# Head normalisation and rotary addition on GpSimd in a three-part transformer block

## The diff under test

Three things change in attention. GpSimd multiplies the transposed head outputs with the inverse sums, in the second head of each group before that head's mask; VectorE keeps the transposition out of PSUM and the reciprocal (`invert`). GpSimd adds the two rotary products, in steps 3 and 4 ahead of the mask; VectorE keeps the two multiplications. VectorE transposes back in the fourth head of a group instead of the third (`hq in (1, 3)`).

```diff
+                def add_rotary(b, s, first):
+                    bank, before = pj(b, (U_QR, U_KR)[s])
+                    if not first:
+                        pool.wait_ge(rot_parted, N_ROT * b)
+                    pool.wait_ge(pj_free[bank], before + 1)
+                    pool.nop(nofuse=True)
+                    nc.gpsimd.tensor_tensor(rot[:, s, :], turned[:, 0, :], turned[:, 1, :], ALU.add).then_inc(rot_ready, 1)
+                def normalise(b, g, first=False):
+                    half = g % 2
+                    pool.wait_ge(norm_step, 2 * (NG * b + g) + 1)
+                    pool.nop(nofuse=True)
+                    if not half and not (first and g == 0):
+                        pool.wait_ge(on_ready, 2 * b + g // 2)
+                        pool.nop(nofuse=True)
+                    nc.gpsimd.tensor_tensor(on_T[:, :, half * HD:(half + 1) * HD], o_T[:, :, 0:HD],
+                                            inv_sum[:].unsqueeze(2).broadcast_to([P, T // 32, HD]),
+                                            ALU.mult).then_inc(norm_step, 1)
...
                     for s in range(NH):
...
+                        if s % GH == 1 and not (first and s == 1):
+                            if s == 1:
+                                normalise(b - 1, NG - 1)
+                            else:
+                                normalise(b, s // GH - 1, first)
+                        if rest and s in (3, 4):
+                            add_rotary(b + 1, s - 3, False)
                         mask(b, s)
...
-                    if not first:
-                        dve.wait_ge(rot_parted, N_ROT * b)
                     if not (first and s == 0):
                         dve.wait_ge(rot_ready, 2 * b + s)
...
-                    dve.wait_ge(pj_free[bank], before + 1)
-                    nc.vector.tensor_tensor(rot[:, s, :], turned[:, 0, :], turned[:, 1, :], ALU.add).then_inc(rot_ready, 1)
...
-                def normalise(b, g, first=False):
-                    step = 2 * (NG * b + g)
-                    half = g % 2
+                def invert(b, g):
                     dve.wait_ge(o_free, o_weighed(b, g) + 1)
                     nc.vector.reciprocal(inv_sum[:], o_T[:, :, HD]).then_inc(norm_step, 1)
-                    dve.wait_ge(norm_step, step + 1)
-                    if not half and not (first and g == 0):
-                        dve.wait_ge(on_ready, 2 * b + g // 2)
-                    nc.vector.tensor_tensor(on_T[:, :, half * HD:(half + 1) * HD], o_T[:, :, 0:HD],
-                                            inv_sum[:].unsqueeze(2).broadcast_to([P, T // 32, HD]),
-                                            ALU.mult).then_inc(norm_step, 1)
...
-                        if hq in (1, 2) and not (first and g == 0):
+                        if hq in (1, 3) and not (first and g == 0):
                             at, start = ((b, g - 1), first) if g else ((b - 1, NG - 1), False)
                             if hq == 1:
-                                todo += [lambda: untangle(*at, start), lambda: normalise(*at, start)]
+                                todo += [lambda: untangle(*at, start), lambda: invert(*at)]
                             elif at[1] % 2:
                                 todo += [lambda: turn_back(*at)]
                         if rest:
                             for u in STEP_UNITS.get(s - 1, ()):
                                 if u in (U_QR, U_KR):
                                     todo.append(lambda u=u: rotate(b + 1, (U_QR, U_KR).index(u), False))
```

More of the change, by code:

```diff
@@ L1037, in _ @@
                 for s in range(2):
+                    add_rotary(0, s, True)
                     part_rotary(0, s)
@@ L1047, in _ @@
                 body(NB - 1, False, 0)
+                normalise(NB - 1, NG - 1)
             @block.vector
@@ L1224, in _ @@
                 untangle(NB - 1, NG - 1)
-                normalise(NB - 1, NG - 1)
+                invert(NB - 1, NG - 1)
                 turn_back(NB - 1, NG - 1)
```

## The computation

```python
x = x + 0.5 * ffn(layernorm(x))          # top-1 of 8 experts
x = x + attention(layernorm(x))          # the part that is changed
x = x + 0.5 * ffn(layernorm(x))

# attention: x is 16 x 512 x 256, 16 heads of 16, rotary part of 32, float32
c_kv   = x @ W_kv_down
k_rope = rotary(c_kv @ W_k_rope); q_rope = rotary(x @ W_q_rope)
k, v   = c_kv @ W_k_up, c_kv @ W_v_up;  q = x @ W_q
scores = (q k^T + q_rope k_rope^T) / sqrt(48), causal
attn   = softmax(scores) @ v
return attn @ W_o
```

## Where the time went without the edit

| | before |
|---|---|
| time, median of 3 runs (lowest, highest) | 1640.8 us (1634.83, 1644.9) |
| profiled execution: time, span | 1639.71 us, 1638.0 us |
| mean granted TensorE clock | 0.95 of full speed |
| busy: PE, DVE, ACT, POOL | 83%, 67%, 49%, 44% of the span |
| in attention, 600 to 800 us: PE, DVE, ACT, POOL busy | 181.39, 134.72, 92.60, 74.86 us of 200 |

### Profiler output for the unedited kernel

One profiled execution on the slowest core, in us unless ns is written; L12 is line 12 of the kernel. 1 busy time (PEld: TensorE's weight loads), 2 busy tenths in 40 slices (PEclk: granted clock), 3 DMA queues, 4 the chain that ended last, 5 costly groups with the idle time before them and its releaser, 6 DMA issues. The chain is left out here.

```text
span 1638.0 us, 35507 instructions
## 1 busy us (share of the span) xinstructions
PE 1357.5 (83%) x9216; PEld 813.5 (50%) x9217; DVE 1101.2 (67%) x3148; ACT 799.8 (49%) x1731; POOL 715.3 (44%) x1155
## 2 busy tenths in 40 slices
PE   6885993489889989898999998989898994886795
PEld 4663671244445445454454454544544552664574
DVE  6996882465766767667667676676675652898685
ACT  5883661144444445444444454444444452776463
POOL 3774772233424334333343343333432422567475
PEclk9997996699999999999999999999999997998898
DMA  5444651534426345354363453543634522343563
GB/s 189 142 150 139 189 180 35 135 101 114 129 80 169 94 109 151 109 126 122 84 167 100 106 151 106 129 122 84 167 90 103 152 56 68 114 146 124 151 189 108
DMA packets 150806, 203.94 MB, mean 125 GB/s; under 512 B 19898, under 2 KB 125906, under 8 KB 150610
## 3 DMA queue, kind: packets, MB, share of 16 engines
q1 hardware_dynamic: 121170, 117.91, 24.8%
q0 software_dynamic: 28416, 84.19, 19.7%
q10 hardware_dynamic: 1152, 1.07, 0.2%
HBM read 82.71 MB, written 72.13 MB: 95 GB/s over the span
## 5 line engine op out<-in xcount | busy, mean ns | idle before, releaser
L1276 ACT ACTIVATE at_probs<-bank 128x512 f32<-128x512 f32 (+1 forms) x768 | 381.7, 524 | 316.4 <-PE bank L1383 303.1
L1012 POOL TENSOR_SCALAR_AFFINE_SELECT at_probs<-at_probs 128x256 f32<-128x256 f32 x512 | 201.8, 419 | 492.4 <-ACT at_probs L1276 491.5
L1381 PE MATMUL bank<-at_qs,at_ks_hi 97*128 97x512 f16 (+3 forms) x1024 | 309.2, 302 | 23.1 <-ACT at_probs L1276 20.8
L1366 PE MATMUL bank<-at_ks_hi,at_qs 96*128 96x128 f16 (+3 forms) x1024 | 277.1, 304 | 39.4 <-DMA at_ks_hi<-scratch_k_hi 23.8
L1383 PE MATMUL bank<-at_qs,at_ks_lo 96*128 96x512 f16 (+3 forms) x1024 | 281.3, 300 | 0.0
L1115 DVE TENSOR_REDUCE at_nmax<-bank 128x2 f32<-128x512 f32 x128 | 87.7, 686 | 173.3 <-PE bank L1368 173.3
L1368 PE MATMUL bank<-at_maskq,identb 128*128 128x128 bf16 x1024 | 202.3, 223 | 0.0
L1120 DVE TENSOR_REDUCE at_nmax<-bank 128x1 f32<-128x512 f32 x256 | 163.0, 676 | 23.1 <-PE bank L1368 22.6
L697 PE MATMUL bank<-ffn_we,f_sxT 128*128 x576 | 160.9, 404 | 9.9 <-issue 9.0
L1381 PEld LDWEIGHTS bank<-at_qs,at_ks_hi 97*128 97x128 f16 x1024 | 100.2, 98 | 130.8 <-ACT at_probs L1276 53.9
L300 POOL DMA_INDIRECT routed<-f_rows,f_row_i x128 | 126.6, 989 | 68.8 <-DVE f_row_i L523 36.4
(11 more groups left out here) (142 smaller groups left out, 2266.6 us busy)
## 6 DMA issues: line engine op xcount, KB each, us to landing
f_srow<-routed SPq DMA_DIRECT2D x144, 130.0 KB, 2.2
at_qs<-at_rot_q POOLq DMA_DIRECT2D x64, 256.0 KB, 4.0
at_ks_hi<-at_rot_k_hi POOLq DMA_DIRECT2D x64, 256.0 KB, 5.0
at_ks_lo<-at_rot_k_lo POOLq DMA_DIRECT2D x64, 256.0 KB, 5.6
f_x<-in_x SPq DMA_DIRECT2D x16, 512.0 KB, 4.0
at_x<-x SPq DMA_DIRECT2D x16, 512.0 KB, 5.3
scratch_q<-at_q SPq DMA_DIRECT2D x16, 512.0 KB, 2.8
scratch_k_hi<-at_k_hi SPq DMA_DIRECT2D x32, 256.0 KB, 2.4
```

The source lines that it names most:

```text
L1012: nc.gpsimd.affine_select(out=tiles, in_=tiles, compare_op=ALU.is_ge, fill=0.0, base=0, pattern=[[0, 2], [1, P]], channel_multiplier=-1).t ...
L1276: nc.scalar.activation(probs[:, g % 2, hq, at:at + n], SC[(h + j) % 2][:, 0:n], ACT.Exp, scale=SCALE).then_inc(probs_ready, 1)
L1366: nc.tensor.matmul(out[:, k * n:(k + 1) * n], qs[0:KC, slot, i * P:(i + 1) * P], ks_hi[0:KC, slot, 0:n], start=True, stop=False)
L1381: nc.tensor.matmul(bank[:, at:at + n], ks_hi[:, slot, keys], qs[:, slot, kt * P:T], start=True, stop=False)
```

## A guess before measuring

The prediction took TensorE to bound attention, with only its waits on VectorE movable: 24 us gained against 20 us lost and about 2 us for the longer chain, nearly nothing, so 1639 us, range 1620 to 1660.

## Timing with the edit

Run time went up by 0.89%.

| | before | after |
|---|---|---|
| time, median of 6 runs (lowest, highest) | 1641.66 us (1634.83, 1644.9) | 1655.57 us (1649.92, 1660.55) |
| ratio to before, 95% interval | | 1.0089 (1.006 to 1.0119) |
| profiled execution: time, span | 1639.71, 1638.0 us | 1660.55, 1658.8 us |
| mean granted TensorE clock | 0.95 | 0.935 |

What follows compares the result with a forecast made beforehand.

Steps and rivals of the forecast that it cites:

- That the change can move only TensorE's waits on VectorE: Attention: TensorE is busy nine tenths of the window; only its waits of about 1.5, 1.2 and 0.8 us a sequence can move.
- The gain, forecast at 1.5 us a sequence, 24 us in all: Last three groups of a sequence: multiplications leave VectorE's reductions, so TensorE waits about 1.5 us less, 24 us over 16 sequences.
- The wait before the maxima's scores: TensorE's wait on VectorE in attention, about 0.8 us a sequence, most of it counted as gained.
- the wait before the transposition of the maxima: TensorE's wait on VectorE in attention, about 1.2 us a sequence, two thirds counted as gained.
- GpSimd had room for its new work: Attention: GpSimd idles over half of the window; its addition, about 1.15 us, ends before ScalarE asks for it.
- The allowance of 2 us for the longer chain at start and end: Start and end of the work: the longer chain costs about 2 us in all.
- The loss, forecast at 1.3 us a sequence: Step 3: transposition back ahead of the query's rotation adds about 1.3 us to TensorE's 1.5 us wait, 20 us over 15 sequences.
- The way to the other side, that GpSimd's work delays VectorE or the masks: Attention: GpSimd's longer work removes the gain, only the later rotation counts, 1660 us; slower by over 1% had chance 0.25.

## Review

### Why the prediction was wrong

**The main cause.** The change does two things that nearly cancel. Moving the multiplications and additions to GpSimd gains 22 us (1618.94 us with the whole change but the rotation ahead of the transposition back, against 1640.94 before; the later place of the transposition is in that run too, and what it does by itself behind the rotation was not measured). Moving the transposition back into the fourth head of a group costs 36 us (1676.76 us with that alone), because in step 3 of a sequence it stands ahead of the rotation that frees the PSUM bank which TensorE waits for. In the changed kernel that place costs 36.6 us (1655.57 less 1618.94). Of these, 21 are the clock: with the wait left as long, but filled with ten unused products on TensorE, the kernel took 1634.62 us against 1655.57. The other 16 us (1634.62 less 1618.94) are the wait itself; by TensorE's rows it grew by 16.7 us.

**That the change can move only TensorE's waits on VectorE.** This step failed. The waits do count: 16 us of the loss are the longer wait itself. But the change also moved TensorE's clock, which the forecast put at nothing, and that was 21 us: ten unused products put into the wait gave them back, with VectorE's work left as it was.

**The gain, forecast at 1.5 us a sequence, 24 us in all.** Near in size, 22 us, but made up otherwise and so in part luck. The wait before the maxima's scores went from 12.8 us over 15 sequences to nothing; the wait before the transposition of the maxima, of which two thirds were counted as gained, went only from 19.0 to 15.7 us with the rotation put first, or 14.6 in the kernel after. That is 16 us. The other 6 are TensorE's products: from the first key projection to the last TensorE was busy 827.3 us with the rotation put first, against 833.6 before. About 3 of them are the clock, by an estimate (half of the time at half clock, 3 us in place of 10); the rest stays open, and so does the share of the additions in the 22 us. GpSimd had room for its new work: the additions took 1.26 us (about 1.15 forecast) and the multiplications 0.62 us each, and ScalarE didn't wait for the additions. The allowance of 2 us for the longer chain at start and end fits, but isn't shown: outside the stretch from the first key projection to the last the profiled execution took 1.7 us more than before, and executions of one kernel differ by more than that.

**The loss, forecast at 1.3 us a sequence.** The mechanism of the wait was right, and its size nearly so: it grew from 22.7 to 39.4 us, 1.2 us at 14 of the 15 waits, against 20 us forecast. The difference is small: the transposition and the reduction take 1.20 us from start to start, not 1.3, and the first of the 15 waits didn't grow. Here the sum failed. It took the wait as TensorE's only loss, and left out that the clock falls at it. The wait of 1.5 us before had let the clock fall in 1 of 15 sequences; that of 2.7 us did so in 12 of 14, and the products behind it then ran at half speed. The query projection, four products that took 1.98 us at full clock, took 3.78 us. Time at half clock in attention went from 10 to 68 us. The term left out was worth 21 us, more than the 20 that the forecast gave to the whole loss, and it turned 0.4% faster (1634.62 us, with the wait filled) into 0.9% slower.

The page named TensorE: Matmul & The Clock Gate of the Trainium skill, in its section HAM oscillation — how this bites in real kernels, describes this pattern for waits on DMA: a repeated wait lets the clock throttle, what follows starts cold every time, and the penalty is half of the throttled time. This case agrees in kind, for waits on VectorE and at 12 of 14 of them. By that rule the 58 us more at half clock would cost 29 us, an estimate; the run with the wait filled gives 21, and that decides.

**The way to the other side, that GpSimd's work delays VectorE or the masks.** Refuted as the cause: all of that work stayed in the run with the rotation put first, which is 22 us faster than before. The forecast named 1660 us for this way, and 1655.57 us lies near it by coincidence: there the gain was to stay away and the wait alone to cost 20 us, and in fact the gain came and the loss was 36 us.

### What to carry to other kernels

Price a wait of TensorE at more than its length: look in narrow windows at the granted clock during it and after it, and count the products that follow at half speed. Here a wait longer by 16.7 us in all cost 36.6 us. An operation moved to relieve a busy engine has to go behind whatever frees a buffer for the bottleneck; here one swap in VectorE's list gave those 36.6 us back. A break-even made of two large terms deserves one run that takes them apart, since the better half can be had by itself.

### What the runs showed of the hardware

- A wait of 2.7 us on VectorE in place of 1.5 made the clock fall from 2.4 to 1.2 GHz in 12 of 14 sequences, where before it fell in 1 of 15, and behind it TensorE stayed at half clock though it was busy without a break (616 to 621 us in the windows of the kernel after). That a wait of the same length did it in some sequences and not in others is seen, its reason not settled.
- Products whose result nobody uses paid for themselves: ten of them a sequence, put into the wait for the projection bank, made the kernel after 21 us faster (1634.62 us against 1655.57).
- VectorE's normalisation of the next sequence (`at_xn`, 128x256) went from 404 to 526 ns a piece on average in the kernel after, and is 527 with the rotation put first. With the transposition back moved alone and nothing more on GpSimd, it stayed between 403 and 413. In the trace the first pieces start beside GpSimd's addition; the longest took 898 ns. GPSIMD Engine Reference of the Trainium skill, in its section Specifications, says that GpSimd shares its SBUF interfaces with VectorE and that the two contend in some forms of instruction; the longer rows fit that, but no run here had the addition alone on GpSimd. Over 56 pieces it is 7 us of VectorE's time, and the kernel with the rotation put first gained 22 us in spite of it.
